# Centring a fused weight map once instead of a norm's activations in every block

### Which function is being tuned?

```python
mod = (silu(c) @ wmod)                     # six modulation vectors of 1024
...
syn = x @ ce_syn_w + ce_syn_b
attn = (syn @ ce_wv + ce_bv) @ ce_wo + ce_bo
h2 = layer_norm(syn + attn, ce_n1g, ce_n1b)   # over the 1024 features
ff = relu(h2 @ ce_f1w + ce_f1b) @ ce_f2w + ce_f2b
h2 = layer_norm(h2 + ff, ce_n2g, ce_n2b)
e2 = h2 @ ce_gen_w + ce_gen_b
```

### What does the change do?

`m2` in SBUF is centred in place: eight sums over 1024 outputs stand behind modulation columns 16 to 23, eight subtractions behind columns 24 to 31. The bias is summed over its columns, split into two bf16 parts, summed over partitions by TensorE, and centred too. The store of `m2` to DRAM moves from before the product `e1t` to behind it in ScalarE's program, and waits for the centring. In each block the mean matmuls, the pair sums, the subtraction of the mean, and the variance's correction by the squared mean go away for the first norm; ScalarE takes the logarithm from PSUM. The second norm stays as it was.

```diff
@@ tensor: the mean of the bias, and the statistics
+            def bias_mean():
+                t.wait_ge(S["dve"], C.at("dve", "b2 split"))
+                p = take("F", "b2m", "dve")
+                for part in range(2):
+                    m = t.matmul(p[:, 0:1], ones[:], b2h[:, part:part + 1], start=part == 0,
+                                 stop=part == 1)
+                m.then_inc(S["mm"], C.sig("mm", "b2m"))
...
             product("m2", f1t, "cwo", range(2), a, synL)
             run(a, 8)
+            bias_mean()
...
                         bm, bq = (6, 7) if n == 0 else (4, 5)
+                        if nm == "n1":
+                            stat((q, nm, n), p, 4, None, xb[:, 2 + n, :], None, bq)
+                            if p == 3:
+                                frees[bq] = ("act", (q, nm, n, "ln"))
+                            continue
                         stat((q, nm, n), p, 4, (xb[:, n, :], p == 3), xb[:, 2 + n, :], bm, bq)
@@ scalar: the store of the fused map, and the rstd of the norm
             def store_images(nm, n, flat):
                 s.wait_ge(S["act"], C.at("act", (nm, n // 2 - 1, 7)))
+                if nm == "m2":
+                    s.wait_ge(S["dve"], C.at("dve", "m2 centred"))
...
             product("m2", range(2), a)
-            store_images("m2", 4, acc16[:, 0:8192])
             run(a, 8)
             for j in range(2):
                 product("e1t", range(j, j + 1), a, e1t)
...
+            store_images("m2", 4, acc16[:, 0:8192])
             product("e2t", range(2), a, e2t)
             s.wait_ge(S["m2st"], 16)
             product("m1", range(1), a)
...
                 split_evac("m1", 0, 8, u, AF.Gelu, lambda c: b1c[:, c:c + 1],
-                           {2: ("n1", 0), 3: ("n1", 1)})
+                           {})
                 evac_waiting()
                 for n in range(2):
-                    rstd_of((q, "n1", n), n)
+                    key = (q, "n1", n)
+                    s.wait_ge(S["mm"], C.at("mm", key + ("stat", 3)))
+                    s.activation(var[:, n, :], P[bank_of[key + ("meansq",)]][:], AF.Ln,
+                                 bias=epsc[:, 0:1]).then_inc(S["act"], sig(key + ("ln",)))
+                    s.wait_ge(S["act"], C.at("act", key + ("ln",)))
+                    s.activation(rstd[:, n, :], var[:, n, :], AF.Exp, scale=-0.5).then_inc(
+                        S["act"], sig(key + ("rstd",)))
@@ vector: the centring
+            def fused_row(i):
+                return image["m2"][:, :, i // 4, :, i % 4, :]
+
+            def sum_fused(i):
+                if i == 0:
+                    v.wait_ge(S["act"], C.at("act", ("m2", 1, 7)))
+                v.reduce_sum(wvm[:, i:i + 1], fused_row(i), mybir.AxisListType.XYZ).then_inc(
+                    S["dve"], sig(("m2 sum", i)))
+                if i == 7:
+                    done(("m2 sum", 7))
+                    v.tensor_scalar(wvm[:, 8:16], wvm[:, 0:8], RINV, None, ALU.mult).then_inc(
+                        S["dve"], sig("m2 mean"))
+
+            def centre_fused(i):
+                done("m2 mean")
+                v.tensor_scalar_sub(fused_row(i), fused_row(i), wvm[:, 8 + i:9 + i]).then_inc(
+                    S["dve"], sig("m2 centred"))
...
+            split_bias_sum()
             run(a, 8)
+            centre_bias()
             for mc in range(16, 24):
                 run(a, 1)
                 modulation(mc)
+                sum_fused(mc - 16)
...
             for mc in range(24, 32):
                 run(a, 1)
                 modulation(mc)
+                centre_fused(mc - 24)
...
                         if fc >= 2:
                             done((q, nm, "out", fc - 2, n))
-                        v.tensor_tensor(xb[:, (2 * fc + n) % 4, :], z[:, fc, half(n)],
-                                        meanb[:, n, :], ALU.subtract).then_inc(
-                            S["dve"], sig((q, nm, "sub", fc, n)))
+                        if nm == "n2":
+                            v.tensor_tensor(xb[:, (2 * fc + n) % 4, :], z[:, fc, half(n)],
+                                            meanb[:, n, :], ALU.subtract).then_inc(
+                                S["dve"], sig((q, nm, "sub", fc, n)))
...
-                    v.tensor_tensor(xb[:, n, :], z[:, 2 * p, half(n)], z[:, 2 * p + 1, half(n)],
-                                    ALU.add).then_inc(S["dve"], sig((q, nm, "pair sum", p, n)))
+                    if nm == "n2":
+                        v.tensor_tensor(xb[:, n, :], z[:, 2 * p, half(n)],
+                                        z[:, 2 * p + 1, half(n)], ALU.add).then_inc(
+                            S["dve"], sig((q, nm, "pair sum", p, n)))
...
-                    if g == 4:
-                        variances("n1")
```

More of the change, by code:

```diff
@@ L186, in build_nc @@
         wvm = sbt("wvm", [128, 24])
+        b2s = sbt("b2s", [128, 2])
+        b2h = sbt("b2h", [128, 2], BF16)
         modx = sbt("modx", [128, 2, 2048], BF16)
@@ L1252, in centre_values, with split_bias_sum, centre_bias @@
                             S["dve"], sig(("wv centred", i)))
+            def fused_row(i):
[13 more added lines that the diff above has]
+                    S["dve"], sig("m2 centred"))
+            def split_bias_sum():
+                done("b2 all")
+                v.reduce_sum(b2s[:, 0:1], b2c, mybir.AxisListType.X).then_inc(
+                    S["dve"], sig("b2 sum"))
+                done("b2 sum")
+                v.tensor_copy(b2h[:, 0:1], b2s[:, 0:1]).then_inc(S["dve"], sig("b2 high"))
+                done("b2 high")
+                v.tensor_tensor(b2h[:, 1:2], b2s[:, 0:1], b2h[:, 0:1], ALU.subtract).then_inc(
+                    S["dve"], sig("b2 split"))
+            def centre_bias():
+                v.wait_ge(S["mm"], C.at("mm", "b2m"))
+                v.tensor_scalar(b2s[:, 1:2], P[bank_of["b2m"]][:, 0:1], RINV, None,
+                                ALU.mult).then_inc(S["dve"], sig("b2 mean"))
+                done("b2 mean")
+                v.tensor_scalar_sub(b2c, b2c, b2s[:, 1:2]).then_inc(S["dve"], sig("b2 centred"))
+                C.value["dve", "b2m"] = C.now["dve"]
             def centre_value_bias():
@@ L1595, in normalise @@
                             done((q, nm, "out", fc - 2, n))
-                        v.tensor_tensor(xb[:, (2 * fc + n) % 4, :], z[:, fc, half(n)],
-                                        meanb[:, n, :], ALU.subtract).then_inc(
-                            S["dve"], sig((q, nm, "sub", fc, n)))
+                        if nm == "n2":
+                            v.tensor_tensor(xb[:, (2 * fc + n) % 4, :], z[:, fc, half(n)],
+                                            meanb[:, n, :], ALU.subtract).then_inc(
+                                S["dve"], sig((q, nm, "sub", fc, n)))
                     for n in range(2):
                         o = xb[:, (2 * fc + n) % 4, :]
-                        done((q, nm, "sub", fc, n))
-                        v.tensor_mul(o, o, rstd[:, n, :]).then_inc(
+                        if nm == "n2":
+                            done((q, nm, "sub", fc, n))
+                        v.tensor_mul(o, o if nm == "n2" else z[:, fc, half(n)],
+                                     rstd[:, n, :]).then_inc(
                             S["dve"], sig((q, nm, "mul", fc, n)))
```

### What did one profiled run look like?

How to read it: one execution, slowest core, us unless ns; L and a number is a source line. 1 busy time by engine, 2 the same in 40 slices (tenths; PEclk the granted TensorE clock), 3 DMA queues, 4 the chain that set the end, 5 groups by cost and what they waited for, 6 DMA issues and landing times.

```text
span 4013.8 us, 54567 instructions; the slowest of 8 cores (3992.6 to 4013.8 us)
## 1 busy us (share of the span) xinstructions
PE 3864.5 (96%) x18791; PEld 1784.9 (44%) x19156; DVE 1675.1 (42%) x3068; ACT 1290.4 (32%) x2044; POOL 318.8 (8%) x605
## 2 busy tenths in 40 slices
PE   6889899989999999999999999999999999999999
PEld 3434444434444444444444444444444444444444
DVE  1554244365265425265145325255236323343363
ACT  2354323243233223244243223335242220152412
POOL 1100000001000000001000000001000000010000
PEclk9989999999999999999999999999999999999999
DMA  9867553446377645335353735335433844354334
GB/s 185 168 156 150 138 101 90 90 162 132 71 146 172 179 84 126 85 109 128 64 121 115 195 85 126 82 103 126 83 101 91 203 78 76 71 133 81 90 80 130
DMA packets 124136, 472.18 MB, mean 118 GB/s; under 512 B 11993, under 2 KB 18525, under 8 KB 121566
## 3 DMA queue, kind: packets, MB, share of 16 engines
q0 software_dynamic: 86544, 351.84, 42.6%
q1 hardware_dynamic: 34496, 107.49, 7.5%
q10 hardware_dynamic: 2830, 9.33, 0.8%
HBM read 629.58 MB, written 76.02 MB: 176 GB/s over the span
## 4 chain that ended last, share of the span: by engine, by line
PE 92%; DMA 4%; issue 2%; DVE 2%; ACT 0%; another core or an unknown queue 0%; ACTq 0%; DVEq 0%; SPq 0%; POOL 0%; POOLq 0%
PE p L389 36%; PE p L720 27%; PE p L776 16%; PE p L830 5%; PE p L529 3%; PE p L400 1%; DMA stmp<-wmod 1%; PE p L476 1%; DMA wring<-w 1%; PE p L399 1%; DMA xz<-x_fm 1%; DVE gtmp L1294 0%; PE p L508 0%; DMA ml_split<-wring 0%; DMA wring<-ml 0%
## 5 line engine op out<-in xcount | busy, mean ns | idle before, releaser
L720 PE MATMUL p<-u,wring 128*128 128x512 bf16 x5023 | 1112.0, 379 | 7.7 <-DVE hA L1512 2.7
L389 PE MATMUL p<-hbuf,wring 128*128 128x512 bf16 x4000 | 901.3, 381 | 18.6 <-DMA wring<-w 9.8
L720 PEld LDWEIGHTS p<-u,wring 128*128 128x128 bf16 x5120 | 500.0, 98 | 609.3 <-issue 8.2
L389 PEld LDWEIGHTS p<-hbuf,wring 128*128 128x128 bf16 x4096 | 399.5, 98 | 493.8 <-issue 27.8
L1626 DVE TENSOR_TENSOR u<-stmp,p 128x512 bf16<-128x512 bf16 x256 | 176.1, 688 | 763.5 <-PE p L389 663.0
L1088 ACT ACTIVATE stmp<-p 128x512 bf16<-128x512 f32 x256 | 152.8, 597 | 706.2 <-PE p L389 681.5
L776 PE MATMUL p<-hbuf,wring 128*128 128x512 bf16 x1323 | 343.8, 380 | 9.7 <-DVE wring L1480 8.6
L389 PE MATMUL p<-xz,wring 128*128 128x512 bf16 x1506 | 331.2, 379 | 1.6
L1417 DVE SCALAR_TENSOR_TENSOR acc<-gtmp,dcols,acc 128x512 f32<-128x512 f32 x384 | 283.3, 743 | 0.0
L1435 DVE TENSOR_TENSOR gtmp<-p,grow 128x512 f32<-128x512 f32 x192 | 132.7, 691 | 325.5 <-PE p L720 321.9
L1044 ACT ACTIVATE hA<-p 128x512 f32<-128x512 f32 x224 | 132.6, 598 | 417.8 <-PE p L776 412.9
(11 more groups left out here) (198 smaller groups left out, 3256.1 us busy)
## 6 DMA issues: line engine op xcount, KB each, us to landing
wring<-w POOLq DMA_DIRECT2D x192, 512.0 KB, 7.2
wring<-ml_split POOLq DMA_DIRECT2D x48, 896.0 KB, 5.1
wring<-ml POOLq DMA_DIRECT2D x80, 512.0 KB, 8.7
wring<-f POOLq DMA_DIRECT2D x64, 512.0 KB, 5.1
wring<-m_split POOLq DMA_DIRECT2D x36, 896.0 KB, 5.3
wring<-m_sc POOLq DMA_DIRECT2D x44, 512.0 KB, 4.6
wring<-c POOLq DMA_DIRECT2D x40, 512.0 KB, 8.1
xz<-x_fm SPq DMA_DIRECT2D x32, 512.0 KB, 7.3
```

What stands on the lines that cost most here:

```text
L389: m = t.matmul(p[:, cols], lhs(k), rhs(k), start=k == 0, stop=k == n - 1)
L720: m = t.matmul(p[:], w[:, k, :], u[:, k, half(n)], start=k == 0, stop=k == 15)
```

### What were the times without the change?

| | |
|---|---|
| median of 3 runs | 4018.45 us (4016.91 to 4035.25) |
| profiled execution | 4015.55 us, slowest core's span 4013.8 us |
| the other cores' spans | 3992.6 to 4012.1 us, granted clock 0.989 to 0.991 |
| TensorE busy | 3864.5 us (96%) |
| VectorE busy | 1675.1 us (42%) |
| ScalarE busy | 1290.4 us (32%) |
| chain that ended last | PE 92%, DMA 4%, issue 2%, DVE 2% |
| TensorE idle before a matmul, largest causes | L568 on VectorE 17.7 us, the value weights 14.7 us, L399 on ScalarE 13.6 us and on VectorE 10.5 us |

### What was expected?

TensorE, busy 96% of the span, was taken to bound the kernel. The terms summed as 4018.4 - 6.9 + 3.9 - 5.6 + 2 = about 4012 us, range 3998 to 4024.

### What happened to the run time?

Change in run time: -0.21%.

The changed kernel takes 4010.17 us in the median against 4019.79 us before (21 runs of each); the ratio is 0.9979, 95% interval [0.9971, 0.9987], so 8.4 us less (0.0021 x 4019.8), between 5.2 and 11.7. The medians of the runs that the ratio counts are 4018.24 us (13 runs) and 4009.29 us (16 runs). The forecast was 4012 us, 6.4 us less than before. The profiled execution took 4015.62 us; its slowest core is core 1 with 4013.9 us, where the profile before showed core 4.

What follows compares the result with a forecast made beforehand.

Steps and rivals of the forecast that it cites:

- VectorE's and ScalarE's relief: In the blocks: pair sums, subtractions, variances, squares and copies that leave ran in the shadow of matmuls and bring nothing.
- Sums over the map: In the set-up stretch, before modulation column 24: eight sums, 9.8 us, nearly hidden behind that column's 9.6 us transfer wait.
- the sums bind: In the set-up stretch: columns can arrive up to 11.9 us sooner; the sums then bind first, leaving 5.6 us of gain.
- Subtractions: In the set-up stretch, up to the next x load: eight at 0.49 us where VectorE had no gap, all 3.9 us charged.
- The moved store: In the set-up stretch: moving 2.1 MB behind it brings modulation columns sooner, 5.6 us gained, and costs 2 us at the x load.
- the worst case: Late store delays the x load by its full 6.7 us, transfers come no sooner, sums aren't hidden: 4032 us.
- The forecast of +0.3 us for the set-up: Set-up stretch: 3.9 us for subtractions, less 5.6 us from sooner columns, plus 2 us at the x load.
- the x load's term: Behind the set-up stretch: the moved 2.1 MB meet the x load; 2 us charged, much falling beside or after it.
- The term of the blocks: In four token blocks, expert 2's first norm loses eight mean matmuls each: 6.9 us off TensorE, all on the path.

Runs made afterwards that it cites:

- the second comparison: Changed kernel run again beside the kernel before and the changed kernel with 32 mean matmuls put back; changed 4015.93 us for 4022.99 us, ratio 0.9983.

### Why was the prediction right, and which terms were off?

**The main cause.** The kernel is faster because 32 matmuls of 128x512, the means of one norm in four blocks, left an engine that is busy 96% of the span. With as many unused matmuls put back into the changed kernel and nothing else, it took 4021.88 us, where the kernel before took 4021.96 us and the changed one 4015.10 us in the same comparison. With the blocks' change made, the map left uncentred and its store in its old place, the gain was 6.6 us [5.0, 8.3]. The forecast for this term was 32 x 0.215 = 6.9 us, all of it on the path. In the trace of one core the turn of the statistics falls from 0.87 to 0.44 us in each of 16 places and the next product follows at once. The spacing of matmuls behind this is 0.216 us (four start 0.865 us after the four before). The Trainium skill, page "TensorE: Matmul & The Clock Gate", section "Back-to-back issue gap", gives 512 columns at 2.4 GHz plus 2.5 ns, about 216 ns, as the gap of an isolated matmul, and about 131 ns per matmul as measured in a sustained stream. This trace's stream agrees with the first figure and not with the second. Put back in number, the matmuls cost a little less than their spacing: 6.2 us [4.7, 7.5] for 32, and 24.0 to 26.3 us for 128, 0.19 to 0.21 us each.

**VectorE's and ScalarE's relief brings nothing.** The forecast said that their pair sums, subtractions, squares and copies ran in the shadow of matmuls. VectorE's busy time fell from 1675.1 to 1651.3 us although 13.6 us of centring were added. With TensorE's matmuls put back and VectorE and ScalarE still relieved, the kernel stood 1.2 us [0.0, 2.4] under the kernel before; with only the set-up change made, and all engines' work in the blocks as before, also 1.2 us [-1.8, 4.0]. So the relief shows no gain of its own.

**Sums over the map are hidden.** Forecast: nearly hidden, because column 24 waited 9.6 us for its transfer. Measured: 9.7 us of sums were added and VectorE still waited 6.3 us there, 4.8 to 6.3 us over the eight cores. One step missed: the forecast had the sums bind once the transfers came sooner; the transfer bound all the time.

**Subtractions cost what was charged, nearly.** Forecast 3.9 us, since VectorE ran there without a gap. From column 24 to the next norm's first subtraction took 32.3 us before and 35.5 us after, 3.2 us more. The forecast charged eight durations of 0.49 us; the next instruction starts 0.40 us after a subtraction, and 8 x 0.40 is 3.2. VectorE's timeline in the changed kernel, core 1:

```profile
211.85 0.48 DVE L1296 TENSOR_SCALAR acc<-acc,wvm 128x1024 bf16<-128x1024 bf16 x1
212.25 0.75 DVE L1239 SCALAR_TENSOR_TENSOR sT<-hA,dcols,rstd 128x512 bf16<-128x512 bf16 x1
```

The same 1024 elements cost 1216 ns in a sum and 486 ns in a subtraction of a scalar. The Trainium skill, page "VectorE: DVE Perf Modes", section "The perf-mode tier table", has `tensor_reduce` in the 1x mode only and `tensor_scalar` on bf16 up to 4x; this trace agrees in the order, at a ratio of 2.5.

**The moved store: gain right in size but not in its reason, cost too small.** Forecast: the modulation columns come 5.6 us sooner, since 2.1 MB leave a stretch in which the DMA engines are full, and the same bytes cost 2 us at the x load behind it. Measured: column 24 came 5.0 us sooner (211.2 to 206.2 us, medians of the cores). The forecast took 5.6 us out of up to 11.9 us on the ground that the sums would bind; they did not bind, so that the figure came out is luck. At the x load the step failed in size: from the norm's first subtraction to the fourth piece of x took 18.7 us before and 25.8 us after, 7.1 us more, which is close to the 6.7 us that the forecast had as the worst case. With the map left uncentred and only the store moved, the same stretch grew from 19.0 to 26.1 us: the store is the cause, not the subtractions. The transfers of the changed kernel between 225 and 275 us, core 1 (output, input, queue, count, KB, us from issue to landing), show what the store meets:

```profile
wring<-m_sc POOLq DMA_DIRECT2D x4, 512.0 KB, 30.9
x_sc<-xz SPq DMA_DIRECT2D x1, 2048.0 KB, 20.1
m_sc<-acc ACTq DMA_DIRECT2D x1, 2048.0 KB, 28.9
xz<-x_fm SPq DMA_DIRECT2D x4, 512.0 KB, 18.1
```

In the kernel before, the same store between 125 and 165 us, core 4, landed in 11.4 us:

```profile
m_sc<-acc ACTq DMA_DIRECT2D x1, 2048.0 KB, 11.4
```

And of the two other transfers, in the kernel before between 225 and 275 us, on core 1 as above:

```profile
x_sc<-xz SPq DMA_DIRECT2D x1, 2048.0 KB, 14.9
xz<-x_fm SPq DMA_DIRECT2D x4, 512.0 KB, 12.0
```

The moved store meets two transfers on the path, not one. The program lets the x load start only when the store of x1 (`x_sc`), issued ahead of it, has landed. From the issue of the x1 store to the issue of the x load it took 14.9 us before and 17.5 us after (medians of the cores), and from there to the fourth piece of x 17.3 and 21.4 us: 2.6 and 4.1 us of the 7.1. With the map left uncentred and only the store moved these were 14.9 and 17.8 us, and 17.3 and 21.9 us. The forecast had much of the store fall beside or behind the load, and left out that it delays the x1 store that the load waits for. On core 1 the store was issued at 230.8 us and was 28.9 us on its way, to about 259.7 us; the x load was issued from 249.5 us on. How the transfers share the DMA engines in this time was not taken apart further.

**Why the sum still came out.** The stretch's measured terms are -5.0, +3.2 and +7.1 us, +5.3 together, where the forecast had +0.3. TensorE indeed had the fourth piece of x 5.4 us later, but it started the next keys only 3.3 us later (24.2 us between them before, 22.1 after). The time of the whole kernel shows even less: with the set-up change alone it was -1.2 us [-4.0, +1.8]. Where the last few us are made good, between 290 us and the end, wasn't isolated and stays open; the traces have the first block start 0.6 us later in the median of the cores' differences, which is less than the profiles of one set-up differ among themselves. The forecast of +0.3 us for the set-up lies within the measured interval, but by luck: the x load's term was 5 us too kind, and a recovery that the forecast did not have made up for it. The term of the blocks, 6.9 us, was right for its reason.

### What carries over to other kernels?

When TensorE is busy 96% of the span, price a change by its matmuls' turns (0.22 us for 512 columns here) and count other engines' relief as nothing until a wait of TensorE names them. A transfer moved out of a full stretch isn't gone: look at what it meets where it lands, and at what waits for that in turn. Where a load on the chain is in flight there, or waits for a store that is, charge its bytes in full; here 2.1 MB cost 7.1 us of that stretch, though little of it was left at the end. Test such a claim by putting back the one engine's work alone, many times over if the effect is small. And compare like cores: the profiled slowest core was core 4 before and core 1 after, and within one execution column 24 differed by 5 us between the cores of a pair.

### What did the hardware show that I had not expected?

An idle TensorE pays twice. In the first block of the changed kernel, core 3, it waited 10.34 us, and the matmuls behind it ran at half pace for about 5 us. The kernel before has the same, with a wait of 10.04 us at 845.4 us, so it is no part of the gain.

```profile
842.53 1.86 PE L793 MATMUL p<-kring,wring 128*128 128x512 bf16 x4 [10.34 <-ACT hA L1063]
844.19 1.91 PE L793 MATMUL p<-vring,wring 128*128 128x512 bf16 x4
845.89 1.91 PE L793 MATMUL p<-hbuf,wring 128*128 128x512 bf16 x4
847.60 1.20 PE L793 MATMUL p<-vring,wring 128*128 128x512 bf16 x4
848.63 1.03 PE L793 MATMUL p<-hbuf,wring 128*128 128x512 bf16 x4
849.49 1.03 PE L793 MATMUL p<-kring,wring 128*128 128x512 bf16 x4
```

Groups of four matmuls start 1.7 us apart at first and 0.86 us apart later. The granted clock was 0.50 from 842.5 to 847.6 us and 1.00 from 853 to 862 us, the levels of 1.2 and 2.4 GHz. Twelve matmuls at 1.7 us per four cost 2.5 us over the idle time itself. From 247 to 262 us, where TensorE waits for x, the granted clock of core 1 is 0.77 before and 0.81 after.

The cores come in pairs of unequal span. In the profile of before, core 0 has 4011.9 and core 1 3994.9 us; cores 2 and 3, 4 and 5, 6 and 7 differ by 18 to 20 us as well. In the changed kernel's runs it is now one, now the other of a pair that is longer, so the slowest core of a die stands some 11 us above the mean of its cores (4011.9 and 4000.9 us for the changed kernel in the second comparison). In the profile of before, part of it is there by 214 us: column 24 started at 214.2 us on core 0 and 208.7 us on core 1, and TensorE later waited for split weights, which VectorE prepares for the seven-product scheme, 8.2 us on core 0 and 2.5 us on core 1. The rest wasn't traced. The Trainium skill, page "HBM Reference", section "Specifications (TRN2)", says that the two cores of a pair share their memory's bandwidth; no run here shows whether that is behind it. The mean over a die's four cores spreads a little less than the slowest of the four (standard deviations over undisturbed dies 2.1 and 2.9 us for the kernel before, 2.4 and 2.7 us for the changed one) and was the better measure of effects of some 5 us.
